# Turning the router's gates with TensorE transposes and one contiguous store, in place of a VectorE block transpose, a scattered store and a reload

**Profile.** The page is one execution under the profiler, slowest core; times in us unless marked ns, Lnnn a source line. Parts: engine busy times, 40 slices in busy tenths (PEclk is TensorE's granted clock), DMA queues, the critical chain, the costliest instruction groups (busy, mean ns, idle before and its releaser), DMA issues.

```text
span 129.1 us, 2451 instructions
## 1 busy us (share of the span) xinstructions
PE 116.4 (90%) x797; PEld 78.1 (60%) x797; DVE 93.4 (72%) x396; ACT 59.3 (46%) x173; POOL 30.5 (24%) x61
## 2 busy tenths in 40 slices
PE   6899999999999999999999999999997999998300
PEld 2556786878645787663676993657664556665300
DVE  0858537698989855888247169966989999479792
ACT  1548765556738576104666460053740015705431
POOL 4423503325230133120000222230110043331531
PEclk9999999999999999999999999999999999999975
DMA  3548800000000028700000295000039559520202
GB/s 113 145 109 236 222 20 3 0 0 3 0 5 0 0 62 321 279 5 0 0 0 1 77 364 222 1 0 5 3 72 372 221 191 355 197 82 0 81 3 81
DMA packets 9370, 12.42 MB, mean 96 GB/s; under 512 B 3169, under 2 KB 5998, under 8 KB 9358
## 3 DMA queue, kind: packets, MB, share of 16 engines
q1 hardware_dynamic: 8254, 12.08, 27.9%
q10 hardware_dynamic: 1104, 0.20, 0.8%
HBM read 11.16 MB, written 1.11 MB: 95 GB/s over the span
## 4 chain that ended last, share of the span: by engine, by line
PE 56%; DVE 19%; DMA 8%; ACT 5%; POOL 4%; issue 4%; SPq 1%; POOLq 1%; DVEq 0%
PE ps_t L899 10%; PE ps_s L761 7%; PE ps_o L786 5%; PE ps_s L875 5%; DMA gate_all<-gates 5%; PE ps_o L815 4%; POOL rstd L408 4%; DVE stats L1111 3%; PE ps_t L773 3%; PE ps_c L875 3%; ACT probs L497 2%; PE ps_c L911 2%; PE ps_a L830 2%; DVE neg_max L1139 2%; DMA x_in<-in_L_attn_x 2%
## 5 line engine op out<-in xcount | busy, mean ns | idle before, releaser
L408 POOL TENSOR_TENSOR rstd<-var_eps,minus_half 128x2 f32<-128x2 f32 (+1 forms) x33 | 25.3, 771 | 92.8 <-DVE var_eps L1116 49.4
L786 PEld LDWEIGHTS ps_o<-v,probsT 128*128 128x128 f32 x128 | 15.6, 191 | 4.5 <-ACT probsT L502 4.1
L899 PE MATMUL ps_t<-gated,w 128*64 128x256 f32 x128 | 17.0, 389 | 1.1 <-DVE gated L1225 1.1
L786 PE MATMUL ps_o<-v,probsT 128*128 128x128 f32 x128 | 17.5, 279 | 0.4 <-ACT probsT L502 0.3
L761 PE MATMUL ps_s<-xnT,yT 128*128 128x512 f32 x32 | 16.0, 596 | 0.1
L497 ACT ACTIVATE probs<-ps_s,neg_max 128x512 f32<-128x512 f32 x16 | 11.0, 687 | 11.1 <-DVE neg_max L1139 11.0
L1139 DVE TENSOR_REDUCE neg_max<-ps_s 128x1 f32<-128x512 f32 x16 | 10.9, 688 | 5.0 <-PE ps_s L761 4.9
L899 PEld LDWEIGHTS ps_t<-gated,w 128*64 128x64 f32 x128 | 8.0, 136 | 9.1 <-DVE gated L1225 4.8
L1225 DVE SCALAR_TENSOR_TENSOR gated<-ps_s,b_minus,gate_all 128x512 f32<-128x512 f32 x14 | 9.9, 743 | 2.0 <-PE ps_s L875 1.9
L502 ACT ACTIVATE probsT<-ps_t 128x512 f32<-128x512 f32 x16 | 9.5, 593 | 2.5 <-PE ps_t L773 2.3
L518 ACT ACTIVATE spikes<-ps_o,bias_half 128x512 f32<-128x512 f32 x6 | 4.1, 687 | 13.8 <-PE ps_o L815 13.7
(11 more groups left out here) (179 smaller groups left out, 208.4 us busy)
## 6 DMA issues: line engine op xcount, KB each, us to landing
gate_all<-gates SPq DMA_DIRECT2D x12, 512.0 KB, 6.2
gate_all<-gates SPq DMA_DIRECT2D x8, 256.0 KB, 3.6
x_in<-in_L_attn_x SPq DMA_DIRECT2D x3, 256.0 KB, 3.7
w<-in_L_ffn_W SPq DMA_DIRECT2D x3, 256.0 KB, 4.3
out<-x_out SPq DMA_DIRECT2D x3, 256.0 KB, 2.0
x_in<-in_L_attn_x SPq DMA_DIRECT2D x2, 128.0 KB, 2.6
out<-x_out SPq DMA_DIRECT2D x2, 128.0 KB, 1.7
w_enc<-in_L_ffn_W_enc SPq DMA_DIRECT2D x1, 128.0 KB, 2.5
```

The lines of the kernel that those rows point to most:

```text
L408: nc.gpsimd.tensor_tensor(rstd[part], var_eps[part], minus_half[:, t0:t1], ALU.pow).then_inc(g_rstd[n], 1)
L786: mm = nc.tensor.matmul(attn_out(t), probsT[:, b % 2, t, k], v[:, b % 2, k], start=(k == 0), stop=(k == T - 1))
L899: mm = nc.tensor.matmul(ps_t[h * M:(h + 1) * M, 0:SH], w2[:, e], gated[:, e, h * SH:(h + 1) * SH], start=False, stop=(e == E - 1))
```

**Timings so far.**

| what | before |
|---|---|
| time, median of 3 runs | 131.05 us (130.9 to 133.09) |
| profiled execution, time / span | 131.05 us / 129.1 us |
| TensorE busy | 116.4 us (90%) |
| VectorE busy | 93.4 us (72%) |
| ScalarE busy | 59.3 us (46%) |
| GpSimd busy | 30.5 us (24%) |
| mean granted TensorE clock | 0.982 |
| DMA | 9,370 packets, 12.42 MB; 3,169 packets under 512 B |
| chain of waits, share of the span | PE 56%, DVE 19%, DMA 8%, ACT 5%, POOL 4%, issue 4% |

**Computes.**

```python
x = x + LN(attention(LN(x)))                      # B=4, S=512, D=128
cont = sigmoid(LN(x) @ W_enc + b_enc) @ W_s2c + b_s2c         # 64 features per token
probs = softmax(cont @ Wr + br)                               # 8 experts
topk_w, topk_idx = top_k(probs, 2); topk_w = topk_w / sum(topk_w)
gate = sum(one_hot(topk_idx, 8) * topk_w[..., None], axis=1)  # token x expert
h = relu(einsum('tm,emh->eth', cont, W1) + b1)
y = einsum('eth,ehm->etm', h, W2) + b2
expert_out = einsum('etm,te->tm', y, gate)
decoded = sigmoid(expert_out @ W_c2s + b_c2s) @ W_dec + b_dec
x = x + LN(LN(decoded) * ln_g + ln_b)
```

**Change tried.** The gates stay with tokens on partitions. TensorE turns them tile by tile into a PSUM bank, ScalarE copies the eight rows to `gateT`, and from there its queue stores them to DRAM in eight contiguous rows. The load of `gateT` from DRAM is gone, as is the VectorE transpose. The order of some calls after the loop also changes: in TensorE's program `to_spikes(1)` moves ahead of `route(2)`, in ScalarE's `moe_out(1)` moves ahead of `cont_out(2)`, `second_exp(2)` behind the two `spike2(1, c)`, and `dec_square(1, 0)` ahead of `cont_out(3)`, and in VectorE's `z_stats(0, 0)` moves ahead of the routing of batch 2.

```diff
-        gate = sb("gate", [P, 2, E, T])
-        gate_blocks = sb("gate_blocks", [P, 2, E * T])
+        gate = sb("gate", [P, 2, T, E])
+        def gates_bank(b):
+            return ps_a if b == B - 1 else ps_c[:, 1]
...
 SyncE, for each batch
                 if b >= 2:
                     sp.wait_ge(v_gated, E * (b - 1))
-                    sp.wait_ge(pe_moe, b - 1)
-                else:
-                    sp.wait_ge(g_zero_rows, 4)
-                sp.dma_start(gateT[0:E, b % 2], gates_dram[b].ap()).then_inc(d_gateT[b % 2], 16)
...
 ScalarE
             def gate_out(b):
-                act.wait_ge(v_gate_blocks, b + 1)
-                act.dma_start(gates_dram[b].ap().rearrange("e (t j r) -> j (e t) r", t=T, r=32),
-                              gate_blocks[:, b % 2]).then_inc(d_gate_out[b], 16)
+                act.wait_ge(pe_gT, b + 1)
+                if b == 0:
+                    act.wait_ge(g_zero_rows, 4)
+                if b >= 2:
+                    act.wait_ge(d_gate_out[b - 2], 16)
+                nc.scalar.activation(gateT[0:E, b % 2], gates_bank(b)[0:E], ACT.Identity).then_inc(a_gT, 1)
+                act.wait_ge(a_gT, b + 1)
+                act.dma_start(gates_dram[b].ap(), gateT[0:E, b % 2]).then_inc(d_gate_out[b], 16)
...
-            cont_out(2)
-            moe_out(1)
-            second_exp(2)
+            moe_out(1)            # now the last turn of the loop
+            cont_out(2)
             for c in range(HC):
                 spike2(1, c)
+            second_exp(2)
             spike(3, 0)
             spike(3, 1)
             gate_out(2)
+            dec_square(1, 0)
             cont_out(3)
-            dec_square(1, 0)
             dec_square(1, 1)
...
 TensorE
+            def turn_gates(b):
+                pe.wait_ge(v_gate, 9 * (b + 1))
+                if b == 1 or b == 2:
+                    pe.wait_ge(a_c2s, HC * b)
+                for t in range(T):
+                    mm = nc.tensor.transpose(gates_bank(b)[0:E, t * P:(t + 1) * P], gate[:, b % 2, t], ident[:, :])
+                mm.then_inc(pe_gT, 1)
...
             def hidden_pair(b, p):
                     if p == 1:
-                        pe.wait_ge(v_logit, b + 1)
-                        pe.wait_ge(a_c2s, HC * b)
+                        pe.wait_ge(a_gT, b + 1)
...
             def expert_biases(b):
-                pe.wait_ge(d_gateT[b % 2], 16 * (b // 2 + 1))
+                pe.wait_ge(a_gT, b + 1)
...
                 if more:
                     turn_h(n)
+                if more:
+                    turn_gates(b)
                 scores(m, 3)
+                if not more:
+                    turn_gates(b)
...
-            expert_out(1, 4)
-            expert_out(1, 5)
-            to_cont(2)
-            expert_out(1, 6)
-            expert_out(1, 7)
-            route(2)
+            for e in range(4, E):     # now the last turn of the loop
+                expert_out(1, e)
+            to_cont(2)
+            to_spikes(1)
+            route(2)
             hidden_pair(2, 0)
-            to_spikes(1)
             encode(3, 0)
             encode(3, 1)
+            turn_gates(2)
...
             expert_biases(2)
+            turn_gates(3)
...
 VectorE
-                nc.vector.tensor_tensor(gate[:, i].rearrange("p e t -> p t e"), pick1[:, i], pick2[:, i],
-                                        ALU.add).then_inc(v_gate, 2)
-                dve.wait_ge(v_gate, count + 9)
-                if b >= 2:
-                    dve.wait_ge(d_gate_out[b - 2], 16)
-                nc.vector.transpose(gate_blocks[:, i], gate[:, i].rearrange("p e t -> p (e t)")).then_inc(v_gate_blocks, 1)
+                nc.vector.tensor_tensor(gate[:, i], pick1[:, i], pick2[:, i], ALU.add).then_inc(v_gate, 2)
...
+            z_stats(0, 0)
             router_top(2)
             router_index(2)
             router_gates(2)
-            z_stats(0, 0)
```

More of the change, by code:

```diff
@@ L241, in attention_moe_block @@
         d_ln = sem("d_ln")
-        d_gateT = [sem(f"d_gateT{i}") for i in range(2)]
         d_gate_out = [sem(f"d_gate_out{b}") for b in range(B)]
@@ L274, in attention_moe_block @@
         pe_logit = sem("pe_logit")
+        pe_gT = sem("pe_gT")
         pe_h = sem("pe_h")
@@ L292, in attention_moe_block @@
         a_e2 = sem("a_e2")
+        a_gT = sem("a_gT")
         a_moe = sem("a_moe")
@@ L319, in attention_moe_block @@
         v_gate = sem("v_gate")
-        v_gate_blocks = sem("v_gate_blocks")
         v_gated = sem("v_gated")
@@ L656, in _ @@
                     hT_out(3)
-                if more:
-                    moe_out(b)
-                    cont_out(n)
-            cont_out(2)
-            moe_out(1)
-            second_exp(2)
+                moe_out(b)
+                cont_out(n)
             for c in range(HC):
                 spike2(1, c)
+            second_exp(2)
             spike(3, 0)
@@ L1057, in _ @@
                     turn_h(3)
[L1058 to L1063, removed]
-            expert_out(1, 4)
-            expert_out(1, 5)
-            to_cont(2)
-            expert_out(1, 6)
-            expert_out(1, 7)
-            route(2)
+                for e in range(4, E):
+                    expert_out(b, e)
+                to_cont(n)
+                to_spikes(b)
+                route(n)
             hidden_pair(2, 0)
-            to_spikes(1)
             encode(3, 0)
             encode(3, 1)
+            turn_gates(2)
             decode(1, 0)
```

**Outcome.** Slower: a run takes 0.72% more time than it did.

The kernel after took 131.82 us (131.42 to 132.07) against 130.93 us before. The ratio is 1.0072 with a 95% interval from 1.0045 to 1.0098, so the change costs 0.9 us (0.6 to 1.3).

The account below looks back on a forecast made before the run. The prediction took TensorE, busy 116.4 of 129.1 us, to bound the kernel where the change acts. It summed 1.3 + 0.6 + 0.2, less 0.2 for VectorE's transpose and 0.2 for slack, to 1.7 us: 132.7 us, range 131.2 to 134.3.

Parts of the forecast that it names:

- Four transposes cost 0.44 us of TensorE in each of batches 0, 1 and 2, 1.3 us in all: TensorE, batches 0, 1 and 2: transposes put between back-to-back work add 3 x 0.44 = 1.3 us.
- The transposes of batch 3 are free: TensorE, ahead of batch 2's first expert product: they fall where it stood idle 0.84 us and cost nothing.
- The way of the gates to the broadcast comes out even: Gates to DRAM: a VectorE transpose and reload go, about 0.5 us is added, shorter write and later TensorE offset it.
- the 0.8 us wait: TensorE's one wait of 0.8 us, which the prediction said the 5.96 us broadcast of the gates ended.
- ScalarE's copy of `cont` behind two squares brings the logits 0.6 us later: Tail, batch 3: the copy ends near 96.1 us, not 94.96, so the logits come about 0.6 us later.
- ScalarE's new copies cost 0.2 us by themselves: ScalarE, batch 0 or 1: the copies can hold up an exponential by some tenths, entered as 0.2 us.
- Without VectorE's transpose the first gated product comes 0.2 us earlier: VectorE, ahead of the first gated product: the transpose no longer made there takes 0.2 us off the sum.
- The route to no loss, transposes in gaps of TensorE and an earlier broadcast: Transposes fill TensorE's waits for its next weights, shorter write brings each batch's broadcast forward 0.5 us: 130.6 us.
- side: Whole kernel: slower by 1.7 us; chances 0.03 faster, 0.77 within 2%, 0.20 slower.
- the 0.2 us taken off for slack: Whole kernel: a deduction of 0.2 us from the summed loss, for slack.

**Why the time rose by 0.9 us, and where the forecast of 1.7 us went wrong.**

The main cause is TensorE time. TensorE is busy for 90% of the span, and the new transposes of batches 0 and 2 stand between products that follow each other without a gap. With the sixteen transposes alone in the old kernel, and the old way of the gates, the time rose by 0.7 us (ratio 1.0053, 1.0035 to 1.0072) and the trace from 42 us on by 0.93 us: 0.38 us in batch 0, 0.11 in batch 1 and 0.44 in batch 2. The whole change rose by 0.9 us (ratio 1.0072) and its trace by 0.90 us: 0.37 us in batch 0, 0.29 us in batch 1, 0.49 us in batch 2, less 0.25 us up to the end. The 0.29 us of batch 1 have another cause, the later broadcast of the gates.

- **Four transposes cost 0.44 us of TensorE in each of batches 0, 1 and 2, 1.3 us in all.** Right in batches 0 and 2, with 0.37 + 0.49 = 0.86 us, and wrong in batch 1, where they cost TensorE nothing. They fell into its wait for ScalarE's copy of the softmax at 70 us: the attention product behind them began 18.70 us after the hidden pair of batch 0, against 18.71 us before. That the three stretches together still lost 1.15 us is luck, as the broadcast cost 0.29 us in batch 1. The Trainium skill, "TensorE: Matmul & The Clock Gate", Part 4, gives about 275 ns for a TensorE transpose of 128x128 bf16 within a kernel and says that its result goes to PSUM and needs a VectorE copy after it; the trace, with f32, agrees with 272 to 273 ns for each, overlapped to 0.44 us for four, and here ScalarE makes the copy, in 0.57 to 0.59 us.
- **The transposes of batch 3 are free.** Right. They began at 100.13 us, while TensorE waited for the gated product, and its next expert product began at 100.82 us, as soon as that product was there.
- **The way of the gates to the broadcast comes out even.** Wrong by 0.3 us in batch 1. The new store, eight rows in place of 128 short runs, is 0.5 us shorter (1.45 against 1.94 us) and a reload issued in 0.28 us is gone, but a transpose of 0.45 us and a copy of 0.60 us stand ahead of the store. The broadcast was first issued 20.97 us after the hidden pair of batch 0, against 20.66 us before, and took the same time (5.95 and 5.96 us in the chains). The late start repeats: it was 20.98 us in two other kernels with four transposes and the new way (the short broadcast of batch 2, and VectorE's transposes put back), and 20.65 us in the old kernel with the new order, in the old kernel with the transposes, and in the new kernel with one transpose per batch. So copy and store with one transpose are even with the old way, and the other three make the delay. The forecast also had the wrong wait: the 0.8 us wait that it said this broadcast ends is the one of the tail (0.84 us, near 99.8 us), and the broadcast of batch 1 ended a wait of 0.28 us, which grew to 0.55 us. TensorE did not come to it later.
- **ScalarE's copy of `cont` behind two squares brings the logits 0.6 us later.** This is the step that failed. TensorE did not wait for the copy: it ended at 96.19 us, and TensorE came to it at 96.71 us. That the end was forecast at 96.1 us is in good part luck. The 96.1 us were reckoned on the times of the kernel before, and by then the kernel after was 0.75 us late. Counted from the expert product of batch 1 (79.77 before, 80.52 after) the copy was forecast to end after 16.33 us and ended after 15.67 us, while TensorE came after 16.19 us, against 15.71 us before. Two things took the wait away. The transposes held TensorE back (it came after 16.14 us with them alone). And VectorE reached the product that the squares wait for 0.41 us sooner after the logits of batch 2 than with the new order alone, 0.22 us of it by its missing transpose. With the new order alone the wait was there, 0.4 us, and the kernel 0.3 us slower (ratio 1.0024, 1.0012 to 1.0036). From the expert product near 79.8 us to these logits the order alone added 0.42 us, the transposes alone 0.44 us, and the whole change 0.49 us. The sum had added them.
- **ScalarE's new copies cost 0.2 us by themselves.** The same error in small. With one transpose per batch the stretch of batch 0 was 0.29 us longer than before, set by ScalarE's copy and store issue; with four it was 0.37 us longer, set by TensorE. The larger of the two is paid, not both.
- **Without VectorE's transpose the first gated product comes 0.2 us earlier.** Right: 0.23 us. With those transposes put back the gap from gates to that product was 0.36 us in place of 0.13 us, and the ratio 1.0091 (1.0076 to 1.0106), an interval that overlaps that of the change itself.
- **The route to no loss, transposes in gaps of TensorE and an earlier broadcast.** There was such a gap in batch 1 and one ahead of batch 2's expert products, each a wait for another engine; at the places in batches 0 and 2 there was none. The broadcast of batch 1 came 0.31 us later and not earlier.

So the forecast had side and main cause right and was 0.8 us too high, of which 0.6 us is the copy of `cont` and 0.2 us the copies on ScalarE. The errors in batch 1 nearly cancel, and the 0.2 us taken off for slack are about the 0.15 us by which the three batches lost less than 1.3 us.

The time of the transposes can't be had back by making them fewer alone. With one per batch the kernel took only 0.35 us less than the kernel after (ratio 1.0045), because the broadcast of batch 2 then set the tail: the fifth gated product began only at 102.55 us. With that broadcast cut to 8 partitions as well, the time was that of the kernel before (ratio 0.9994, 0.9981 to 1.0007); what ScalarE's copy still costs in batch 0 there (0.29 us) and what VectorE's missing transpose gives back (0.23 us) nearly cancel. With four transposes the same cut left the trace at 85.64 us from 42 us on, against 85.63 us. The timed ratio was 1.0053 (1.0035 to 1.0071) against 1.0072 (1.0045 to 1.0098), so a gain of some tenths from this cut is neither shown nor excluded. Open is also how much of the late broadcast of batch 1 each execution pays. From the hidden pair at 51 us to the product near 79.8 us the kernel before took 28.37 us and the one with the new order alone 28.14 us, though the order does not touch that stretch; three kernels with four transposes and the new way took 28.55 to 28.66 us.

**What to carry to other kernels.**

Price work added to a full engine at its place: what stands ahead of a wait is free up to the length of that wait, and the rest costs its overlapped time. When a change delays several things that meet at one instruction, take the latest of them and not their sum, and count each, and the arrival of its reader, from the same point of the kernel after the change. Before counting on a saving, look for the next limit: here the broadcast of batch 2 lay so close behind TensorE that it took back most of what three transposes fewer gave.

**What the runs showed of the hardware.**

- ScalarE's copy of 8 partitions x 512 numbers out of PSUM took 570 to 587 ns, and a copy of 128 x 512 took 592 ns on average. A sixteenth of the partitions saved 5 to 22 ns.
- The store of 16 KB took 1.94 us as 128 runs of 128 bytes and 1.45 us as eight rows of 2 KB; the queue's packets in the stretch fell from 132 to 16. The saving is only half a microsecond. The Trainium skill, "DMA: Bandwidth & Descriptors", Specifications, has 512 bytes as the least size for full rate; the trace agrees in the direction, 1.94 against 1.45 us.
- Loading 8 columns of weights for a transpose took 83 to 87 ns against 141 ns for 128 columns, but four transposes still took 0.44 us in either form.
- The same five fetches of a broadcast, issued at the same times to within 0.03 us, did not land alike: the fourth landed 5.48 us after its issue in the kernel after and 6.23 us after it with VectorE's transposes put back, which held up a gated product and TensorE behind it.
